# Other places for a projection, a gather, a down product and the first waits in a fused layer

## The chip, the cores and the metric

One NeuronCore of a Trainium2 chip runs the kernel. The metric is the device time of one execution in microseconds (us). The engines are TensorE (PE; its weight loads are PEld), VectorE (DVE), ScalarE (ACT), GpSimd (POOL) and SyncE (SP), which issues most transfers. Each works through its own queue in order and waits on semaphores.

## The reference

One transformer layer over x of 4 x 1024 tokens with 256 features, all in float32:

```
n = layernorm(x)
q, k, v = n @ q_w, n @ k_w, n @ v_w            # 16 heads of 16
s = q k^T / 4 - slope[head] * |i - j|          # causal
x = x + softmax(s) v @ o_w
y = layernorm(x)
e = argmax(y @ centroids.T); alpha = sigmoid(<y, centroids[e]>)
z = layernorm(y) * ln_g[e] + ln_b[e]
x = x + y + alpha * (relu(z @ w1[e] + b1[e]) @ w2[e] + b2[e])
```

Each token goes through one of 8 experts with an inner width of 1024.

## The kernel before

The 4096 tokens are cut into 8 chunks of 512. The program has four parts, and each engine has its instructions for them written out in order; semaphores alone tie the engines together.

**Chunks.** For each chunk, PE turns the normalised rows (line 1604), multiplies by wq and wk (line 1961) and by wv (line 1948). ACT copies the turned rows (line 946 for the first chunk, 950 later) and splits q and k into three bf16 parts with DVE (`residual_part`, line 1272) and POOL; SP stores the parts. DVE takes the statistics of the next rows (line 1213) and normalises them. Before the first product PE waits until all three weights have arrived, on one semaphore, `weights_in`.

**Groups.** 16 groups of four heads (four groups to each batch entry of two chunks). A group has 12 steps; `STEPS` gives each its half of the queries and its 128 keys. The steps 0 to 3 have 512, 384, 256 and 128 columns of queries, the steps 4 to 8 have 512, and the steps 9 to 11 have 384, 256 and 128: those are the narrow steps. In each step PE makes the scores for the exponentials of this group (line 1705) and the values product of two steps earlier (line 1724), and four score chunks of the next group (line 1684), of which DVE takes the row maxima (lines 1242 and 1245). The score chunks and all small jobs share three banks of PSUM, in the order that `ring_jobs` lists: a job waits until the consumer of the job three places ahead of it is done.

From group 4 on, the chunks whose attention is done go through four stages in the same groups, an even group and the odd one behind it for each stage. `chunk_in(n, stage)` says which chunk that is; the names are `one` (even), `two` (odd), `three` (even), `four` (odd). In the even group PE turns the attention's rows in the steps 7 and 9 (`turn_attention`, copied by ACT in `copy_at`, line 975), and projects the first half of the chunk by wo in step 11 (`project`, line 1755). In the odd group it projects the second half in step 1. DVE adds each half to x in `residual` (line 1333), in the steps 0 and 2 of the odd group ahead of these steps' maxima, and takes the row statistics in step 3 (line 1339). Then follow the second and third norm, the affinities, the choice of the expert and the places in the lists. Chunks 0 to 5 go this way, in the groups 4 to 15.

**The end of attention.** Group 15 has no next group, so it has no score chunks. In its steps lie the jobs that choose the first three tiles of 128 tokens (`FIRST_JOBS`), and POOL gathers their rows (`gather_first`, line 835) in the steps 9 and 10; `attention_out` (line 818), which PE's turning of chunk 6 waits for, stands behind it in step 10. Behind group 15 the chunks 6 and 7 are projected, the last output is turned (`turn_output`), the remaining lists are made, and the three first tiles run between these jobs: `up_first` (line 2010), `turn_inner_first`, `down_first` (line 2027). `down_first(k, 0)` and `(k, 1)` are the two halves of one product. ACT stores packed tokens (line 1102); VectorE's choice of the experts of chunk 7 waits for the store of chunk 5, whose buffer it uses.

**Tiles.** A loop over 36 tiles: up (line 2091), turning, down (line 2101).

## Time and profile before

| | us |
|---|---|
| runs, median of 3 | 947.86 (946.99 to 948.75) |
| profiled execution | 950.27 |
| its span, first to last instruction | 948.5 |
| TensorE busy | 908.2 |
| VectorE busy | 637.9 |
| ScalarE busy | 532.4 |
| GpSimd busy | 447.3 |

Of the span, the chunks take from 10 to 112 us, the groups from 112 to 628, the end of attention to 683, the loop of tiles the rest. A busy share is an average over all of these, so the waits are read stretch by stretch: each row of a timeline names in brackets how long the engine was idle before it and what released it. Matmul records of one line that follow one another are merged, and their count is behind the x; a float32 matmul has two records.

### The profile page before, as it was taken

Reading aid. Unit: us, or ns where it says so; the run is one execution under the profiler, and the core shown is the slowest. Engines: PE = TensorE matmul, PEld = TensorE weight load, DVE = VectorE, ACT = ScalarE, POOL = GpSimd, SP = SyncE. Lnnn points to the kernel's source line nnn. Section 1 sums busy time; section 2 is a strip of 40 time slices with the busy share of each in tenths; the row PEclk is TensorE's granted clock in tenths of the full one; section 3 lists DMA queues with packets and bytes.
Section 4 is the critical chain, followed back from the end, with each engine's and each line's share of the span. In section 5 each row is a group of like instructions: output and inputs, shape, how many; then the busy total and the mean of one; then the engine's idle time right before and its main releaser. Section 6 shows DMA issues by size and latency. Waiting matters only on the chain.

```text
span 948.5 us, 19173 instructions
## 1 busy us (share of the span) xinstructions
PE 908.2 (96%) x6079; PEld 544.1 (57%) x6080; DVE 637.9 (67%) x2066; ACT 532.4 (56%) x912; POOL 447.3 (47%) x757
## 2 busy tenths in 40 slices
PE   8999999999999999999999999988999999999998
PEld 4655533333343444433433443455699999999997
DVE  4578788889888888888788888437544344434443
ACT  3554567667666666667567567645543444344342
POOL 4544422332257576667676685756322232232221
PEclk9999999999999999999999999999999999999999
DMA  7887556533652663455446423799211111111100
GB/s 241 193 244 145 150 67 70 69 38 37 87 70 41 97 69 60 78 69 78 80 50 97 82 29 73 252 337 284 91 48 51 40 53 52 49 41 51 45 23 4
DMA packets 68031, 88.57 MB, mean 93 GB/s; under 512 B 9916, under 2 KB 52271, under 8 KB 67763
## 3 DMA queue, kind: packets, MB, share of 16 engines
q1 hardware_dynamic: 60852, 71.36, 38.9%
q0 software_dynamic: 4992, 12.61, 4.5%
q10 hardware_dynamic: 2112, 3.68, 1.4%
q8 instruction: 38, 0.62, 0.3%
q14 instruction: 37, 0.30, 0.1%
HBM read 63.88 MB, written 26.10 MB: 95 GB/s over the span
## 4 chain that ended last, share of the span: by engine, by line
PE 80%; DVE 12%; POOL 2%; issue 2%; DMA 2%; ACT 1%; POOLq 0%; ACTq 0%; DVEq 0%
PE ps L2091 14%; PE ps L2101 13%; PE ps L1684 13%; PE ps L1724 13%; PE ps L1705 10%; DVE ps L1242 6%; PE ps L1961 5%; PE ps L1604 4%; PE ps L1755 2%; PE ps L1948 2%; DVE mx L1245 2%; DMA packed_tokens<-arena 2%; PE ps L2027 1%; DVE st L1339 1%; DVE arena L1227 1%
## 5 line engine op out<-in xcount | busy, mean ns | idle before, releaser
L1024 ACT ACTIVATE arena<-ps 128x1024 f32<-128x1024 f32 (+3 forms) x384 | 295.7, 813 | 113.3 <-PE ps L1705 111.5
L1242 DVE CUSTOM_DVE_ANT_0 ps<-ps,mask_home 128x512 f32<-128x512 f32 (+3 forms) x512 | 240.8, 513 | 39.2 <-PE ps L1684 36.9
L1684 PE MATMUL ps<-arena 99*128 99x512 bf16 (+3 forms) x768 | 229.1, 330 | 17.9 <-DVE mx L1242 10.4
L1684 PEld LDWEIGHTS ps<-arena 99*128 99x128 bf16 x768 | 73.0, 96 | 206.0 <-DVE mx L1242 84.7
L1705 PE MATMUL ps<-arena 102*128 102x512 bf16 (+3 forms) x768 | 188.1, 326 | 0.1
L1245 DVE TENSOR_REDUCE mx<-ps 128x1 f32<-128x512 f32 x256 | 165.6, 686 | 31.6 <-PE ps L1684 29.6
L1724 PE MATMUL ps<-arena 128*32 128x512 f32 (+3 forms) x1536 | 163.6, 498 | 0.0
L826 POOL TENSOR_SCALAR_AFFINE_SELECT arena<-arena 128x512 f32<-128x512 f32 x128 | 81.4, 636 | 151.0 <-ACT arena L1024 150.0
L2091 PEld LDWEIGHTS ps<-arena 128*128 128x128 f32 x1152 | 134.3, 192 | 1.9
L2091 PE MATMUL ps<-arena 128*128 128x128 f32 x1152 | 134.4, 275 | 0.0
L2101 PE MATMUL ps<-arena 128*128 x576 | 130.3, 379 | 0.0
L1176 ACT ACTIVATE arena<-ps,tabT 128x128 f32<-128x128 f32 x144 | 41.0, 368 | 149.0 <-PE ps L2091 149.0
L908 POOL DMA_INDIRECT arena<-packed_tokens,ids x36 | 37.5, 1041 | 171.2 <-DVE arena L1583 157.3
L2101 PEld LDWEIGHTS ps<-arena 128*128 128x128 f32 x576 | 106.6, 190 | 13.1
L1563 DVE TENSOR_SCALAR arena<-ps,tabT 128x128 f32<-128x128 f32 x144 | 40.6, 344 | 94.4 <-PE ps L2091 94.3
L1705 PEld LDWEIGHTS ps<-arena 102*128 102x128 bf16 x768 | 68.5, 98 | 33.7 <-ACT arena L1024 4.4
L1242 DVE DVE_READ_ACCUMULATOR2_ANT mx<- 128x1 f32 x512 | 71.9, 140 | 0.0
L1184 ACT COPY arena<-arena 128x2048 f32 x36 | 68.3, 1900 | 4.2 <-DMA packed_tokens<-arena 2.2
L1604 PE MATMUL ps<-identF,arena 128*128 128x128 f32 x417 | 63.8, 275 | 6.5 <-POOL arena L818 3.2
L1961 PE MATMUL ps<-arena 128*128 128x512 f32 x128 | 62.5, 610 | 2.0 <-ACT arena L946 2.0
L1724 PEld LDWEIGHTS ps<-arena 128*32 128x32 f32 x1536 | 30.2, 108 | 57.3 <-issue 40.2
L1604 PEld LDWEIGHTS ps<-identF,arena 128*128 128x128 f32 x417 | 49.2, 141 | 17.2 <-POOL arena L818 3.7
(216 smaller groups left out, 937.9 us busy)
## 6 DMA issues: line engine op xcount, KB each, us to landing
arena<-qk_parts SPq DMA_DIRECT2D x192, 128.0 KB
arena<-in_L_ffn_w_dram SPq DMA_DIRECT2D x16, 1024.0 KB, 11.8
qk_parts<-arena SPq DMA_DIRECT2D x32, 384.0 KB, 3.7
arena<-in_L_attn_x_dram SPq DMA_DIRECT2D x14, 512.0 KB, 5.0
packed_tokens<-arena SPq DMA_DIRECT2D x5, 1026.0 KB, 8.9
packed_tokens<-arena ACTq DMA_DIRECT2D x3, 1026.0 KB, 6.5
arena<-mrows SPq DMA_DIRECT2D x96, 4.0 KB, 1.7
b2r<-in_L_ffn_b_dram SPq DMA_DIRECT2D x1, 1024.0 KB
```

Source lines behind the costliest of these rows:

```text
L826: pool.affine_select(out=block_cols, in_=block_cols, pattern=[[0, HG], [1, P]], compare_op=ALU.is_ge, fill=0.0, base=0, channel_multiplier ...
L1024: act.activation(probs[s % 3][:, 2 * p:2 * p + 2, c:], ps[:, 2 * p:2 * p + 2, c:], ACT.Exp).then_inc(exp_s, 1)
L1184: act.copy(first[:, u], w_cols[:, bass.ds(e * EACH, DC * F)]).then_inc(first_s, 1)
L1242: dve.tensor_tensor_reduce(src, src, maskF[:, HALF - w:], 1.0, LOW, ALU.add, ALU.max, dst).then_inc(max_s, 1)
L1245: dve.tensor_reduce(dst, src, AX, ALU.max).then_inc(max_s, 1)
L1604: return pe.transpose(dst, src, identF[0:rows, 0:rows])
L1684: pe.matmul(ps[:, score_bank(n, s, h), 0:chunk_cols(s)], q_aug[u][0:KS, t // 4, h, (t % 4) * P:(t % 4 + 1) * P], k_aug[u][0:KS, h, c * HAL ...
L1705: mm = pe.matmul(ps[:, h, c:], k_aug[u][0:KE, h, kt * P:(kt + 1) * P], q_aug[u][0:KE, half, h, c:], start=True, stop=not (s in DIAG and st ...
L1724: mm = pe.matmul(ps[32 * h:32 * h + 32, 6, c:], v_grp[u][:, kt, h, :], probs[s % 3][:, h, c:], start=(kt == 0), stop=(s in (3, NS - 1)))
L1961: mm = pe.matmul(ps[:, 2 + i, :], wqkv[:, i // 2, c, m:m + P], xnT[:, f, c], start=(c == 0), stop=(c == DC - 1))
L2091: mm = pe.matmul(ps[:, 1 + b // 4, b % 4 * P:(b % 4 + 1) * P], first[:, u, c * F + b * P:c * F + (b + 1) * P], eT[:, u, c], start=(c == 0) ...
L2101: mm = pe.matmul(ps[:, 5 + u, 0:D], hT[:, b], w_cols[:, bass.ds(e * EACH + (DC * F + b * D), D)], start=(b == 0), stop=(b == FC - 1))
```

## The change

Four places are touched.

At the start there is one semaphore for each weight, and ACT makes a copy of one column as soon as `onesB` is set, into a tile that is written anew later.

In the groups, the attention's rows are turned in the steps 3 and 5 of the even group, and copied by ACT at the head of the steps 4 and 6; the two halves of the projection stand in the steps 10 and 11 of the even group; the residual of the first half stands ahead of the maxima of step 11, that of the second in step 0 of the odd group. The list of ring jobs changes with it.

In group 15, POOL's first two gathers move from the steps 9 and 10 to 10 and 11. Behind it the last values product comes ahead of the projection, and the last output is turned between the two halves of chunk 6's projection; its copy on ACT and its reciprocals on DVE move up with it.

Among the first tiles, `down_first(0, 0)` stands ahead of the last chunk's ranks instead of behind them.

The diff, without the ring's list, which changes as PE's code does:

```
-        weights_in = sem("weights_in")
+        weights_in = [sem(f"weights_in{i}") for i in range(3)]
...
@@ gpsimd, group
-                    if is_last and s in (9, 10):
-                        gather_first(s - 9)
+                    if is_last and s in (10, 11):
+                        gather_first(s - 10)
...
@@ scalar
-                    if s in (8, 10) and one is not None:
-                        copy_at(one, s // 10)
+                    if s in (4, 6) and one is not None:
+                        copy_at(one, s // 6)
...
+            act.wait_ge(ones_s, 1)
+            act.copy(affT[:, 0:1], onesB[:, 0:1])
             copy_xt(1, 0)
...
             copy_o(NG - 1, 1)
+            copy_turned(NG - 1, 1)
             copy_rank(CH - 3)
-            copy_turned(NG - 1, 1)
...
@@ vector
+                        if one is not None and s == NS - 1 and h == -1:
+                            residual(one, 0)
                         if two is not None:
-                            if s in (0, 2) and h == -1:
-                                residual(two, s // 2)
+                            if s == 0 and h == -1:
+                                residual(two, 1)
...
             residual(CH - 2, 0)
+            sum_reciprocals(NG - 1, 1)
             residual(CH - 2, 1)
-            sum_reciprocals(NG - 1, 1)
...
@@ tensor
-            pe.wait_ge(weights_in, 16 * 3)
...
-                    if s == 1 and two is not None:
-                        project(two, 1)
...
-                    if s in (7, 9) and one is not None:
-                        turn_attention(one, s // 8)
+                    if s in (3, 5) and one is not None:
+                        turn_attention(one, s // 5)
...
+                    if s == 10 and one is not None:
+                        project(one, 0)
...
                         if one is not None:
-                            project(one, 0)
+                            project(one, 1)
...
+                    if k == w == 0:
+                        pe.wait_ge(weights_in[2], 16)
...
+                    if k == 0:
+                        pe.wait_ge(weights_in[i // 2], 16)
...
             values(NG - 1, 0, NS - 2)
+            values(NG - 1, 0, NS - 1)
             project(CH - 2, 0)
-            values(NG - 1, 0, NS - 1)
+            turn_output(NG - 1, 1)
             project(CH - 2, 1)
...
             turn_first(0)
-            turn_output(NG - 1, 1)
...
             fill_list(CH - 3)
+            down_first(0, 0)
             rank(CH - 1)
             count_rows()
-            down_first(0, 0)
             down_first(0, 1)
```

PE at the end of group 8 and the beginning of group 9, before: the last values product of step 10, step 11 with its scores for the exponentials (L1705), score chunks (L1684) and values product (L1724), the first half of the projection (L1755), and step 0.

```order
L1724 MATMUL ps<-arena 32x512 x4
L1684 MATMUL ps<-arena 128x512
L1705 MATMUL ps<-arena 128x128 x2
L1684 MATMUL ps<-arena 128x128 x2
L1705 MATMUL ps<-arena 128x128 x2
L1684 MATMUL ps<-arena 128x128
L1724 MATMUL ps<-arena 32x384 x4
L1684 MATMUL ps<-arena 128x128
L1755 MATMUL ps<-wo_home,arena 128x256 x4
L1705 MATMUL ps<-arena 128x512 x2
```

The same place after, where all line numbers of PE's part are 3 higher:

```order
L1727 MATMUL ps<-arena 32x512 x4
L1687 MATMUL ps<-arena 128x512
L1758 MATMUL ps<-wo_home,arena 128x256 x4
L1708 MATMUL ps<-arena 128x128 x2
L1687 MATMUL ps<-arena 128x128 x2
L1708 MATMUL ps<-arena 128x128 x2
L1687 MATMUL ps<-arena 128x128
L1727 MATMUL ps<-arena 32x384 x4
L1687 MATMUL ps<-arena 128x128
L1758 MATMUL ps<-wo_home,arena 128x256 x4
L1708 MATMUL ps<-arena 128x512 x2
```

A first half of the projection has come in ahead of step 11, and the row that stands behind step 11 is now the second half, which stood in step 1 of group 9.

POOL in the steps 9 to 11 of group 15, before: causal selects (L826), the gather of the first tile (L835), `attention_out` (L818).

```order
L826 AFFINE_SELECT arena<-arena 128x4x128 x2
L835 DMA gat<-packed_tokens,ids 128x513
L826 AFFINE_SELECT arena<-arena 128x4x128
L818 TENSOR_TENSOR arena<-turned,rec 128x4x64
L835 DMA mask_home<-packed_tokens,ids 128x513
```

And after:

```order
L826 AFFINE_SELECT arena<-arena 128x4x128 x3
L818 TENSOR_TENSOR arena<-turned,rec 128x4x64
L835 DMA gat<-packed_tokens,ids 128x513
L826 AFFINE_SELECT arena<-arena 128x4x128
L835 DMA mask_home<-packed_tokens,ids 128x513
```

The gather has moved behind `attention_out`.

PE around the ranks of the last chunk, before: the end of `fill_list` (L1809), `rank` (L1790 to L1794), `count_rows` (L1816), the expert's number (L1992) and the first matmul of `down_first(0, 0)` (L2027).

```order
L1809 MATMUL ps<-row_hot,col_hot 128x128
L1790 MATMUL ps<-cumB,onesB 128x32
L1792 MATMUL ps<-ohB,onesB 128x24
L1792 MATMUL ps<-ohB,onesB 128x16
L1792 MATMUL ps<-ohB,onesB 128x8
L1794 MATMUL ps<-ohB,beforeB 128x32
L1816 MATMUL ps<-onesB,cumB 8x1
L1992 TENSOR_LOAD tile_tab
L1992 ISA x2
L2027 ISA
L2027 MATMUL ps<-arena 128x256
```

And after:

```order
L1812 MATMUL ps<-row_hot,col_hot 128x128
L2000 TENSOR_LOAD tile_tab
L2000 ISA x2
L2035 ISA
L2035 MATMUL ps<-arena 128x256
L2035 ISA
L2035 MATMUL ps<-arena 128x256
L2035 ISA
L2035 MATMUL ps<-arena 128x256
L2035 ISA
L2035 MATMUL ps<-arena 128x256
L1793 MATMUL ps<-cumB,onesB 128x32
```

The four matmuls of the first half of the down product stand ahead of the rank.

## Rows read from the trace of the kernel before

**Rows 1.** The page: busy time of each engine, its share of the span, instructions.

```profile
PE 908.2 (96%) x6079; PEld 544.1 (57%) x6080; DVE 637.9 (67%) x2066; ACT 532.4 (56%) x912; POOL 447.3 (47%) x757
```

**Rows 2.** Timeline of the start: start, us, engine, line, operation, count, idle before <-releaser.

```profile
8.14 1.28 ACT L946 ACT_TABLE_LOAD   x1 [8.00 <-PE ps L1604]
...
8.20 0.69 DVE L1317 COPY arena<-ps 128x512 f32<-128x512 f32 x1 [0.53 <-PE ps L1604]
...
9.44 0.58 ACT L946 COPY arena<-ps 128x512 f32<-128x512 f32 x1
...
10.17 8.80 PE L1961 MATMUL ps<-arena 128*128 128x512 f32 x16 [2.00 <-ACT arena L946]
```

**Rows 3.** Timeline, second chunk and start of the third, DVE, ACT and PE.

```profile
22.35 1.41 DVE L1213 BATCH_NORM_STATS2 st<-arena 128x6 f32<-128x256 f32 x4 [1.93 <-DMA arena<-in_L_attn_x_dram]
...
32.70 1.08 ACT L950 COPY arena<-ps 128x512 f32<-128x512 f32 x2
...
34.33 7.03 PE L1961 MATMUL ps<-arena 128*128 128x512 f32 x16
```

**Rows 4.** Timeline, step 11 of group 8 and step 0 of group 9.

```profile
394.21 0.23 PE L1684 MATMUL ps<-arena 99*128 99x128 bf16 x1 [0.38 <-DVE mx L1245]
...
395.22 1.95 PE L1755 MATMUL ps<-wo_home,arena 128*128 128x256 f32 x8
...
397.00 0.60 PE L1705 MATMUL ps<-arena 102*128 102x512 bf16 x2
...
397.30 0.69 DVE L1333 TENSOR_TENSOR arena<-ps,arena 128x512 f32<-128x512 f32 x1 [1.32 <-PE ps L1755]
```

**Rows 5.** Timeline, steps 1 to 4 of group 9.

```profile
401.79 1.89 PE L1755 MATMUL ps<-wo_home,arena 128*128 128x256 f32 x8
...
403.79 0.69 DVE L1333 TENSOR_TENSOR arena<-ps,arena 128x512 f32<-128x512 f32 x1 [1.31 <-PE ps L1755]
...
406.86 0.23 PE L1684 MATMUL ps<-arena 99*128 99x128 bf16 x1 [0.38 <-DVE mx L1242]
...
408.63 0.82 PE L1684 MATMUL ps<-arena 99*128 99x384 bf16 x2 [0.16 <-DVE mx L1242]
```

**Rows 6.** Timeline, steps 9 and 10 of group 15, the last.

```profile
622.92 1.09 ACT L1024 ACTIVATE arena<-ps 128x512 f32<-128x512 f32 x2
...
623.51 1.34 POOL L835 DMA_INDIRECT gat<-packed_tokens,ids  x1 [0.31 <-issue]
...
626.15 0.65 PE L1604 MATMUL ps<-identF,arena 128*128 128x128 f32 x4 [1.77 <-POOL arena L818]
```

**Rows 7.** Timeline, turning and projecting the last chunk behind group 15.

```profile
634.32 0.39 ACT L969 COPY turned<-ps 128x272 f32<-128x272 f32 x1 [0.52 <-PE ps L1604]
...
635.74 1.09 PE L1604 MATMUL ps<-identF,arena 128*128 128x128 f32 x8 [1.46 <-POOL arena L818]
...
636.44 1.07 ACT L975 COPY arena<-ps 128x512 f32<-128x512 f32 x2
...
637.56 3.72 PE L1755 MATMUL ps<-wo_home,arena 128*128 128x256 f32 x16 [0.73 <-ACT arena L975]
```

**Rows 8.** Chain that ended last (start, us, what): the store, the loop's first matmuls.

```profile
636.93 15.80 DMA packed_tokens<-arena
...
683.46 3.57 PE ps L2091 x32
```

**Rows 9.** Timeline, the first down products and their neighbours.

```profile
654.68 0.19 PE L1790 MATMUL ps<-cumB,onesB 128*128 128x32 bf16 x1 [2.38 <-DVE cumB L536]
...
655.62 5.40 PE L2027 MATMUL ps<-arena 128*128 x16 [0.56 <-issue]
...
663.76 0.15 DVE L1516 COPY count_col<-ps 8x1 f32<-8x1 f32 x1 [2.19 <-PE ps L1823]
...
667.99 3.72 PE L2027 MATMUL ps<-arena 128*128 x16 [0.55 <-ACT arena L1131]
```

**Rows 10.** Windows: stretch, length, busy us per engine, PEclk, DMA share, GB/s.

```profile
657.00:658.00 1.00, 1.00 (x4) 0.73 (x3) 1.00 (x4) 0.47 (x2) 1.00 (x2) 0.50 0.56 188
```

More of the change, by code:

```diff
@@ L110, in ring_jobs @@
                 yield "maxima", n, 1
-            if s == 1 and two is not None:
-                yield "proj", two, 1
             if s == OUT_TURN[1] and n > 0:
@@ L120, in ring_jobs @@
                 yield "maxima", n + 1, 0
-            if s in (7, 9) and one is not None:
-                yield "at", one, s // 8
+            if s in (3, 5) and one is not None:
+                yield "at", one, s // 5
             if s == OUT_TURN[0]:
@@ L128, in ring_jobs @@
                 yield "affT", two, 0
+            if s == 10 and one is not None:
+                yield "proj", one, 0
             if s == 10 and is_last:
@@ L132, in ring_jobs @@
                 if one is not None:
-                    yield "proj", one, 0
+                    yield "proj", one, 1
                 if two is not None:
@@ L140, in ring_jobs @@
     yield "proj", CH - 2, 0
+    yield "out", NG - 1, 1
     yield "proj", CH - 2, 1
     yield "rank", CH - 3, 0
-    yield "out", NG - 1, 1
     yield "at", CH - 1, 0
@@ L586, in _ @@
             for i, w in enumerate((wq, wk, wv)):
-                sp.dma_start(wqkv[:, i], w.rearrange("(c p) n -> p c n", p=P)).then_inc(weights_in, 16)
+                sp.dma_start(wqkv[:, i], w.rearrange("(c p) n -> p c n", p=P)).then_inc(weights_in[i], 16)
             load_x(0, 1)
@@ L1381, in group @@
             def group(n, u):
-                two, three, four = (chunk_in(n, stage) for stage in range(1, 4))
+                one, two, three, four = (chunk_in(n, stage) for stage in range(4))
                 for s in range(NS):
@@ L1892, in group @@
                         turn_maxima(n, 1)
-                    if s == 1 and two is not None:
-                        project(two, 1)
                     if s == OUT_TURN[1] and n > 0:
@@ L1902, in group @@
                         turn_maxima(n + 1, 0)
-                    if s in (7, 9) and one is not None:
-                        turn_attention(one, s // 8)
+                    if s in (3, 5) and one is not None:
+                        turn_attention(one, s // 5)
                     if s == OUT_TURN[0]:
@@ L1910, in group @@
                         affinity(two)
+                    if s == 10 and one is not None:
+                        project(one, 0)
                     if s == 10 and is_last:
```

## The prediction

> **What bounds the kernel now.** I read the busy shares first: TensorE (PE) works 96% of the span and no other engine comes near [rows 1]. So a step is worth something only where TensorE waits, or runs at its lower clock, and the task is to find those places and ask which of them the change touches. There are four.
>
> The start: ScalarE (ACT) begins its first copy with a table load of 1.28 us, the copy ends at 10.02, and TensorE stands 2.00 us for it [rows 2]. A little later, in the second chunk, VectorE (DVE) waits 1.93 us for a load of x [rows 3].
>
> The attention groups that carry a chunk: TensorE's waits are short there, 0.38 us here and 0.16 there, nearly always on VectorE's maxima, while VectorE in turn waits 1.32 and 1.31 us for the two halves of a projection [rows 4, 5]. Both engines are close to the limit, so moved work is not free work.
>
> The last group: 1.77 us wait on GpSimd's attention_out [rows 6], then 1.46 and 0.73 us before and after the rows of the last chunk are turned [rows 7].
>
> The stretch between attention and the loop of tiles: the chain runs through a store of packed tokens of 15.80 us [rows 8]. When it lands, VectorE picks the last chunk's experts, and TensorE has stood 2.38 us for them; then the first down product takes 5.40 us for 16 records where the same form later takes 3.72 [rows 9], because the granted clock is 0.50, the lower of its two levels, after that idle stretch [rows 10]. From 683.46 on the loop is back-to-back matmuls [rows 8] and the change leaves it alone.
>
> **The change part by part.** The sum is made against the profiled execution, 950.27 us, of which the span is 948.5; the median of the runs is 947.86, 2.41 below it, and I carry the difference over unchanged.
>
> *Start.* The new one-column copy makes ScalarE load its table while it waits for data anyway. Its first real copy then runs from 8.14 for 0.58 us, VectorE's half ends at 8.89 [rows 2], and with the 0.15 us that lie between 10.02 and 10.17 TensorE starts at 9.04: 1.13 us earlier. That does not all survive. VectorE's statistics of the third chunk hang on a load [rows 3], and behind them in its queue stand the second chunk's residual parts, and ScalarE's copies behind those; this chain does not move with TensorE. ScalarE's last copy ends at 32.70 + 1.08 = 33.78, and TensorE takes it up at 34.33 [rows 3]: 0.55 us of slack is what TensorE can gain if the chain stays. Ends 0 (the chain is tighter than it looks) and 1.13; I take 0.55. The split of the weights' semaphore I cost at nothing: no row shows a wait on the weights, and the copies cover it. With that cover gone it would be worth at most the 0.15 us after the copy.
>
> *Even groups, six of them.* Turning the rows of the attention moves from steps 7 and 9 to 3 and 5: the same matmuls. Its two ScalarE copies, 0.58 us each for this form [rows 2], now stand ahead of the exponentials of steps 4 and 6, and in step 6 behind the copy of the ranks as well; the score rows that take over the ring's banks wait for them. Bounds 0 and 0.58 for each; ScalarE is half idle, so I take 0.1 us each. The second half of the projection comes over from the odd group: 395.22 to the next instruction at 397.00 is 1.78 us. Step 11 changes its wait. Its third score chunk used to wait 0.38 us for the last maximum of step 10; its bank now holds the first half of the projection, so it waits for VectorE's residual: 397.30 less the matmuls' end at 397.00 is 0.30, plus 0.61 of the 0.69 us, about 0.9, less some 0.4 us of score work that TensorE has meanwhile. That is 0.5 to 0.6 for 0.38 [rows 4]. Queued behind this residual on VectorE are the four maxima of step 11, which TensorE meets next; they are the shortest of all steps. Cost of the even half: 1.78 + 0.2 + 0.2 = 2.2, less what the steps 7 to 9 take back now that they are shorter, some 0.2: 2.0 us.
>
> *Odd groups.* The projection leaves step 1, by its row 0.06 us shorter than the other half: about 1.73 us. With it goes VectorE's wait of 1.31 us and the second residual (0.61) from this stretch, the first one stays where it was [rows 5]. So VectorE, which is the limit in these four narrow steps, loses 1.9 us of its way, about as much as TensorE. TensorE's wait of 0.38 in step 3 stays, the short one in step 2 (about 0.3) goes, and the one in step 4 (0.16 and what lies inside the 0.82) grows by about 0.2, since the row statistics now stand closer ahead of it. Saving: 1.73 + 0.3 = 2.0 us; bounds 0.7 (only a residual's worth) and 2.4.
>
> *A pair.* 2.0 less 2.0 is nothing, six times: the heart of the change is a wash, with 0.5 us either way per pair, 3 us in all.
>
> *Last group.* GpSimd's first gather (1.34 us) now stands behind attention_out instead of ahead. The causal select before it needs the exponentials, which end at 622.92 + 1.09 = 624.01; today it starts only when the gather ends, at 624.85. So attention_out and TensorE behind it come 0.8 us earlier, of the wait of 1.77 [rows 6]. The gather itself starts some 2 us later; its rows are turned only after the projection of the chunk before the last, which lies ahead of the wait at 635.74 [rows 7]. Turning the last output ahead of the second half of the projection makes the 1.46 us wait vanish, but ScalarE still runs copy, rank, and scaling in a row, 634.32 to 636.44 [rows 7], before the copies that the last projection waits for; that row can start some 0.3 us earlier beyond the 0.8. So 1.1 us together, bounds 0.5 and 2.2 (both waits).
>
> *The first down product.* Today: wait 2.38, rank, then 16 records in 5.40 us. After: half of them, 3.72 / 2 = 1.86 us, run inside the wait, and only the other half follows the rank. If that keeps the clock at its upper level, TensorE saves 1.86 + 1.68 = 3.5 us here. VectorE cannot follow so far: it waits 2.19 us for TensorE at 663.76 [rows 9], and no more than that can be given back through it; the stores and the last expert's tiles go through TensorE and ScalarE and can use the whole. I take 3.2, bounds 1.5 (the clock falls all the same) and 3.5.
>
> *Sum.* 0.55 + 0 + 1.1 + 3.2 = 4.9 us: 945.4 profiled, **943.0** on the median.
>
> The clock in that stretch deserves a second look. The rows show 0.50 right after TensorE had stood for 2.38 us [rows 9, 10], so filling the gap should keep the level. The Trainium skill (TensorE: Matmul & The Clock Gate, Part 1) says that the monitor's beat runs freely and is not tied to the kernel, so that the same code loses a different number of matmuls at half clock from run to run. By that rule the dip may stay or move, and the sum would be 3.2.
>
> **The rivals.** *The dip or the store stays.* What speaks for it: TensorE still has short idle stretches before the first down product, and the store may not land earlier, since the weight loads that share the DMA engines start about 2.6 us earlier (the 0.8, and one half of a projection, 1.78) when the last values product runs ahead of it. Against: the store takes 15.80 us under load now already, and half the gap is filled. The dip costs 1.7 us, the store 1.1; either gives 944.1 to 944.7, both 945.8.
>
> *The pairs lose.* Both ScalarE copies cost their whole 0.58 us and nothing is recovered: +0.5 us per pair, 3 in all, 946.0. For it: a bank of the ring is now held by ScalarE's copy in the narrowest steps. Against: the exponentials of these steps have had slack.
>
> *The pairs gain.* VectorE's second residual sits in a step with short maxima, and the odd groups save 2.4 us: -0.4 per pair, 940.6.
>
> *Slower.* VectorE bounds the odd group's opening for good: its chain residual, maxima, statistics sets the time and its wait of 1.31 us turns into other waits. Then only the moved residual, 0.7 us, comes back while the even group pays 2.0: +1.3 per pair, 7.8 in all, 950.8. It decides against the change from a saving of less than about 1.2 us per odd group. Against it: 1.31 us of VectorE's own time there is plainly waiting for the projection [rows 5].
>
> **How the numbers follow.** Forecast 943.0: 0.45. Dip or store stays: 0.20, of which a quarter ends within 0.2%. Pairs lose: 0.13, within. Pairs gain: 0.15. Slower: 0.07. A measurement tells 0.2%, 1.9 us, from no change, so faster means below 945.96: 0.45 + 0.15 + 0.15 = 0.75; within 0.2%: 0.05 + 0.13 = 0.18; slower 0.07. The range 940.2 to 946.4 holds all but the slower case and the tails.
>
> **What would show it.** Right: TensorE's first projection at about 9.0; from the third chunk on only about half a microsecond ahead; a pair of groups as long as before, with a longer even group and an odd one shorter by 2 us; the score chunk of step 11 waiting on the residual; attention_out ahead of the gather; the first down product in two pieces at full clock, and the loop of tiles starting about 5 us earlier. Wrong: a pair that changes by over 0.5 us, a granted clock of 0.50 still standing around 655, or the store's landing as the last thing that everything waits for.

## The result and the profile after

| | before | changed |
|---|---|---|
| median of 11 runs, us | 948.38 (946.99 to 949.36) | 946.29 (945.49 to 947.48) |
| profiled execution, us | 950.27 | 946.48 |
| its span, us | 948.5 | 944.7 |
| TensorE busy, us | 908.2 | 906.3 |

The ratio is 0.9975, 95% interval 0.9967 to 0.9984: the change gains 2.1 us where 4.9 were forecast, 946.29 against the predicted 943.0. The two profiled executions differ by 3.8 us, more than the medians. Two later sessions with the same two kernels, below, gave 0.9996 and 0.9994. So there are two questions: where the profile's gain fell short of 4.9, and why most executions don't show even what the profile shows.

The page's busy line of the changed kernel, which answers to [rows 1]:

```profile
PE 906.3 (96%) x6079; PEld 543.4 (58%) x6080; DVE 638.4 (68%) x2066; ACT 531.8 (56%) x913; POOL 448.5 (47%) x757
```

The start in the changed kernel, TensorE's timeline, answers to [rows 2, 3] (in PE's part lines are 3 to 8 higher than before):

```profile
8.97 7.13 PE L1968 MATMUL ps<-arena 128*128 128x512 f32 x16 [0.78 <-DVE arena L1319]
21.44 7.13 PE L1968 MATMUL ps<-arena 128*128 128x512 f32 x16 [1.00 <-ACT arena L950]
33.18 7.13 PE L1968 MATMUL ps<-arena 128*128 128x512 f32 x16 [0.28 <-ACT arena L950]
```

The first projection starts at 8.97 instead of 10.17 and takes 7.13 us instead of 8.80: the half-clock stretch of the first chunk is missing too. At the third chunk 1.15 us of the lead are left.

Group 8, step 11, into group 9, TensorE, answers to [rows 4, 5]:

```profile
392.40 1.89 PE L1758 MATMUL ps<-wo_home,arena 128*128 128x256 f32 x8
395.15 0.23 PE L1687 MATMUL ps<-arena 99*128 99x128 bf16 x1 [0.45 <-DVE arena L1335]
396.16 1.95 PE L1758 MATMUL ps<-wo_home,arena 128*128 128x256 f32 x8
401.60 0.28 PE L1687 MATMUL ps<-arena 99*128 99x256 bf16 x1 [0.36 <-DVE mx L1244]
```

Both halves of the projection stand in group 8, and the third score chunk waits 0.45 us for the residual (L1335), as the prediction had it. Groups 14 and 15 are another matter. TensorE at the opening of group 15 in the changed kernel:

```profile
602.37 0.50 PE L1708 MATMUL ps<-arena 102*128 102x384 bf16 x2
603.20 0.50 PE L1708 MATMUL ps<-arena 102*128 102x384 bf16 x2 [0.34 <-ACT arena L1024]
...
604.74 0.39 PE L1708 MATMUL ps<-arena 102*128 102x256 bf16 x2 [0.30 <-ACT arena L1024]
...
607.12 0.85 PE L1727 MATMUL ps<-arena 128*32 128x384 f32 x8 [0.38 <-POOL arena L826]
```

And ScalarE there:

```profile
601.21 1.94 ACT L1024 ACTIVATE arena<-ps 128x1024 f32<-128x1024 f32 x2 [3.47 <-PE ps L1708]
603.03 0.25 ACT L956 COPY mrows<-ps 48x128 bf16<-48x128 bf16 x1
603.18 1.50 ACT L1024 ACTIVATE arena<-ps 128x768 f32<-128x768 f32 x2
604.57 0.58 ACT L962 COPY arena<-ps 128x512 f32<-128x512 f32 x1
605.04 1.09 ACT L1024 ACTIVATE arena<-ps 128x512 f32<-128x512 f32 x2
```

From 601.21 to 606.1 ScalarE works without a pause, and TensorE and GpSimd wait for its exponentials. In before it was ScalarE that waited there, behind the projection in step 1 (TensorE's row, then ScalarE's):

```profile
602.87 1.99 PE L1755 MATMUL ps<-wo_home,arena 128*128 128x256 f32 x8
```

```profile
605.12 1.09 ACT L1024 ACTIVATE arena<-ps 128x512 f32<-128x512 f32 x2 [1.03 <-PE ps L1705]
```

Group 15 has no next group and no score chunks. Taking the projection out of its opening makes it shorter only until the exponentials set its length; how much that is stands below.

The first down product in the changed kernel, TensorE, answers to [rows 6 to 9]:

```profile
625.84 0.66 PE L1608 MATMUL ps<-identF,arena 128*128 128x128 f32 x4 [0.98 <-POOL arena L818]
...
651.51 1.99 PE L2035 MATMUL ps<-arena 128*128 x8
653.34 0.18 PE L1793 MATMUL ps<-cumB,onesB 128*128 128x32 bf16 x1
...
653.65 1.99 PE L2035 MATMUL ps<-arena 128*128 x8
655.48 1.88 PE L2018 MATMUL ps<-arena,eT_first 128*128 x4
...
659.57 1.98 PE L2018 MATMUL ps<-arena,eT_first 128*128 x4 [1.03 <-issue]
...
679.53 3.73 PE L2098 MATMUL ps<-arena 128*128 128x128 f32 x32
```

The window that answers to [rows 10] (stretch, length, busy us of PE, PEld, DVE, ACT, POOL, PEclk, DMA share, GB/s):

```profile
655.00:660.00 5.00, 3.93 (x25) 2.25 (x25) 4.58 (x23) 4.47 (x11) 2.38 (x4) 1.00 1.06 369
```

The product runs in two pieces of 1.99 us at full clock, TensorE no longer waits 2.38 us, and the next up product starts at 655.48 instead of 660.86 (the row of L2010 behind the 5.40 us in before). But the loop of tiles starts at 679.53 against 683.30: of 5.4 us of lead, 3.8 are left. Most of the loss comes at once: the second half of that up product stands 1.03 us for issue, and starts at 659.57 against 663.66 in before, where it did not wait. A wait of 0.38 to 1.03 us stands at this place in all ten profiled executions with the moved product, here and below, and in none of the seven without it. The profile does not name what it waits for, and the prediction did not count it.

From there on all kernels are alike: every profiled execution, of every kernel below, took 266.9 to 267.1 us more than the start of its loop (946.48 - 679.53; 950.27 - 683.30). So a profiled time tells when its loop began.

### The profile page after: what moved, and what is told of

It reads as the page before. It is cut to its first block, busy times and chain, and to the rows that moved or that the text cites. A ratio compares the mean times of both kernels' runs of the same rounds, so it can differ in the third digit from the quotient of the medians.

```text
span 944.7 us, 19174 instructions
## 1 busy us (share of the span) xinstructions
PE 906.3 (96%) x6079; PEld 543.4 (58%) x6080; DVE 638.4 (68%) x2066; ACT 531.8 (56%) x913; POOL 448.5 (47%) x757
## 4 chain that ended last, share of the span: by engine, by line
PE 80%; DVE 12%; issue 2%; ACT 2%; SPq 1%; DMA 1%; POOL 1%; ACTq 0%; POOLq 0%; DVEq 0%
PE ps L2098 14%; PE ps L1727 14%; PE ps L1687 13%; PE ps L2108 13%; PE ps L1708 10%; DVE ps L1244 6%; PE ps L1608 4%; PE ps L1758 3%; PE ps L1968 3%; PE ps L1953 2%; DVE mx L1247 1%; PE ps L2018 1%; PE ps L2035 1%; DMA arena<-in_L_attn_x_dram 1%; DVE arena L1229 1%
## 5 line engine op out<-in xcount | busy, mean ns | idle before, releaser
L826 POOL TENSOR_SCALAR_AFFINE_SELECT arena<-arena 128x512 f32<-128x512 f32 x128 | 81.6, 638 | 148.8 <-ACT arena L1024 147.9
L733 POOL TENSOR_TENSOR arena<-arena 128x512 bf16<-128x512 f32 x32 | 36.8, 1159 | 41.2 <-ACT arena L1044 41.0
```

The lines of the kernel that those rows point to most:

```text
L826: pool.affine_select(out=block_cols, in_=block_cols, pattern=[[0, HG], [1, P]], compare_op=ALU.is_ge, fill=0.0, base=0, channel_multiplier ...
```

## The experiments

They ran in four sessions, each on one chip, with 25 to 35 executions of before beside them: median 949.84, 950.29, 948.12 and 949.38. A kernel has 12 executions unless said otherwise, and ratios stand against before of the same session. Intervals of differences between two other kernels are my own, by resampling their executions.

### Each part alone

The start alone:

```
-        weights_in = sem("weights_in")
+        weights_in = [sem(f"weights_in{i}") for i in range(3)]
...
+            act.wait_ge(ones_s, 1)
+            act.copy(affT[:, 0:1], onesB[:, 0:1])
             copy_xt(1, 0)
```

> Only the start of the change (one semaphore per weight, the early one-column copy); everything else as before. Theory: TensorE's lead of 1.05 us at the third chunk, which the changed kernel's trace shows, lasts to the end, because every wait behind it hangs on TensorE's own pace: 1.05 us faster than before, against the 0.55 of the prediction. Rival: the lead is used up by the store of packed tokens (15.80 us) or by VectorE's chain there, and the end comes no earlier: 0 to 0.2 us.

Measured: 950.08, ratio 1.0 (0.9985 to 1.0014). That is between 1.4 us faster and 1.3 slower, so neither the theory's 1.05 nor the rival's nothing is excluded. In its profiled execution the first projection began at 8.93, yet took 8.83 us: the half-clock stretch of the first chunk was still there, and at the third chunk 0.5 us of the lead were left (33.84 against 34.33, [rows 3]).

The profiles of all the kernels together say more than this run. With the edit at the start, in eleven profiled executions, the first maxima of the groups are turned at 112.55 to 114.29 us, 113.33 in the mean; without it, in six, at 114.18 to 114.57, 114.36 in the mean. So the edit brings about 1.0 us there. The half-clock stretch of the first chunk stands in all six without it and in two of the eleven with it.

The move inside the groups alone:

```
-            if s in (7, 9) and one is not None:
-                yield "at", one, s // 8
+            if s in (3, 5) and one is not None:
+                yield "at", one, s // 5
...
+            if s == 10 and one is not None:
+                yield "proj", one, 0
```

> Only the move inside the groups (rows turned in the steps 3 and 5, both halves of the projection in the even group). Theory: five pairs of groups cost 2.0 us in the even and give 2.0 us back in the odd group, and the last pair loses 1.5 us, since group 15 has no score chunks for a next group and its opening is bound by ScalarE's exponentials, not by TensorE: 1.5 us slower than before. The prediction's own step (six pairs alike): no change. Rival, ScalarE's copies cost 0.5 us in every pair: 3 us slower.

Measured: 952.39, ratio 1.0018 (1.0005 to 1.0032): slower, by 0.5 to 3.0 us. The theory's 1.5 fits, no change does not, and the rival's 3 stands at the edge.

The end of attention alone:

```
-                    if is_last and s in (9, 10):
-                        gather_first(s - 9)
+                    if is_last and s in (10, 11):
+                        gather_first(s - 10)
...
             project(CH - 2, 0)
-            values(NG - 1, 0, NS - 1)
+            turn_output(NG - 1, 1)
             project(CH - 2, 1)
```

> Only the moves at the end of attention (the gathers one step later, the last values product ahead of the projection, the last output turned between the halves of chunk 6's projection). Theory: attention_out comes 0.8 us earlier and the rest of the moves 0.3 to 0.5 us, and that reaches the end: 1.1 us faster. Rival: the first down product still waits for the choice of chunk 7's experts, which hangs on the store of packed tokens, so nothing of it arrives: 0 to 0.3 us.

Measured: 947.33, ratio 0.9969 (0.9956 to 0.9982): 1.7 to 4.2 us faster, more than the theory gave it. And its profiled execution, 950.53, is its slowest. TensorE there, between the packed stores and the loop:

```profile
669.53 3.69 PE L2011 MATMUL ps<-arena,eT_first 128*128 x8 [0.42 <-issue]
676.23 1.31 PE L1604 MATMUL ps<-identF,arena 128*128 128x128 f32 x10 [3.00 <-ACT arena L1125]
678.32 5.40 PE L2028 MATMUL ps<-arena 128*128 x16 [0.78 <-ACT arena L1131]
683.56 3.73 PE L2091 MATMUL ps<-arena 128*128 128x128 f32 x32
```

And ScalarE:

```profile
660.82 0.37 ACTq L1102 DMA_DIRECT2D packed_tokens<-arena  x1
...
671.99 3.70 ACT L1184 COPY arena<-arena 128x2048 f32 x2 [6.27 <-DMA packed_tokens<-arena]
675.60 0.58 ACT L1125 COPY arena<-ps 128x512 f32<-128x512 f32 x1
```

This is the wait that the prediction did not price. ScalarE stores the last packed tokens at 660.82. Its next long job, two copies of weights (L1184, `lay_first`) into the place that the store reads, waits 6.27 us for the store; behind these 3.70 us in its queue stands the copy (L1125) of the third first tile, for which TensorE stands 3.00 us. The product behind that takes 5.40 us for 3.72: half clock. TensorE had come to this place 4.6 us earlier than before did (669.53 against 674.18), and the loop began 0.3 us later.

The first down product alone:

```
             fill_list(CH - 3)
+            down_first(0, 0)
             rank(CH - 1)
             count_rows()
-            down_first(0, 0)
             down_first(0, 1)
```

> Only the first half of the first down product ahead of the last chunk's ranks. Theory: it fills 1.86 us of a wait of 2.38 us in every execution, of which VectorE's chain lets 1.5 us through, and takes away a half-speed stretch worth 1.7 us that only part of the executions of before have: between 1.5 and 3.2 us faster in the median, about 2.3, and the executions of this kernel lie closer together than those of before. The prediction's step: 3.2 us. Rival, the half-speed stretch costs nothing in the median: 1.5 us.

Measured: 948.18, ratio 0.9982 (0.9970 to 0.9994), 0.6 to 2.9 us faster, its executions 947.39 to 949.46 against 947.41 to 952.24 for before. They lie closer together, as the theory had it; its 2.3 and the rival's 1.5 both lie inside the interval, the 3.2 of the prediction outside.

### What the clock does

Before, and the half product made for nothing ahead of the ranks, with the whole product where it was:

```
             fill_list(CH - 3)
+            down_spare(0)
             rank(CH - 1)
```

> Before with four extra matmuls ahead of the last chunk's ranks: the first half of the first down product made for nothing (1.86 us, its result is written over), the whole product behind the ranks as before. No work leaves the path, so only the clock can gain. Theory: TensorE's idle wait of 2.38 us is what lets the clock fall at the first down product; with the wait filled the half-speed stretch there is gone, up to 1.7 us faster in the executions that had it, 1.0 to 1.7 in the median. Rival, the fall of the clock doesn't hang on this wait and comes at this place or another all the same: 0, or 0.2 us slower.

Measured: 948.89, ratio 0.9980 (0.9970 to 0.9990), 1.4 us faster by medians with more work done, as the theory had it. About 0.4 of it is not the clock: the filler asks for the expert's number too, and the wait of 0.56 us for issue ahead of the whole product [rows 9] is 0.16 now:

```profile
652.61 1.99 PE L2038 MATMUL ps<-arena 128*128 x8 [1.11 <-ACT arena L1131]
...
654.98 3.72 PE L2027 MATMUL ps<-arena 128*128 x16 [0.16 <-issue]
```

The window around that product, in before and then with the filler:

```profile
656.00:662.00 6.00, 6.00 (x19) 4.50 (x18) 5.20 (x23) 2.89 (x7) 3.14 (x4) 0.72 0.88 277
```

```profile
656.00:662.00 6.00, 6.00 (x36) 4.29 (x35) 5.14 (x24) 4.19 (x10) 3.38 (x5) 1.00 0.94 293
```

So the granted clock stays up in this profile where TensorE's wait is filled, and the mean clock of the filler's executions is 0.997 where that of before beside them is 0.995. Filling the wait with useless work brings nearly what the moved product brought in this kernel (1.7 us by medians). The executions of before agree: 124 of them, over the four sessions, by the mean granted clock of each.

| mean clock | executions | mean time, us |
|---|---|---|
| 0.997, 0.998 | 34 | 947.8 |
| 0.995, 0.996 | 64 | 949.7 |
| 0.992 to 0.994 | 26 | 951.5 |

Each such stretch at half clock costs about 1.7 us where nothing hides it (5.40 for 3.72), and the steps of the table are 1.9 and 1.8. Before's profiled execution, at 0.995, had two: one at 11 to 14 us, one at 656 to 659. Which waits bring one is not settled by the code. With the end moves alone TensorE waited 0.96 and 0.53 us ahead of the first down product, which then took 3.72 us; in a kernel shown further down, e14, it waited 0.96 and 0.51, and then:

```profile
651.96 0.19 PE L1793 MATMUL ps<-cumB,onesB 128*128 128x32 bf16 x1 [0.96 <-DVE cumB L536]
...
652.86 6.75 PE L2035 MATMUL ps<-arena 128*128 x16 [0.51 <-issue]
```

This agrees with the rule of the Trainium skill (TensorE: Matmul & The Clock Gate, Part 1) that the monitor runs freely of the kernel, so that one and the same code loses differently from run to run. Here it meant 1.7 us, or 3.0 (6.75 less 3.72), or nothing. Those two kernels differ ahead of this place, but the start shows the same within equal code: behind TensorE's wait of 0.78 us the clock was at half in two of the eleven executions. Nor does the length of a wait tell: behind 1.60 us ahead of the last chunk's projection (e10, below) it stayed up.

### The pairs, one against six

The changed kernel with chunk 5's projection alone in its old places:

```
-                    if s == 10 and one is not None:
+                    if s == 10 and one is not None and one < CH - 3:
                         project(one, 0)
...
+                    if s == 1 and is_last:
+                        project(CH - 3, 1)
```

> The changed kernel with the projection of chunk 5 alone (groups 14 and 15) back in its old places: first half in step 11 of group 14, second half in step 1 of group 15, the residuals with them. Theory: group 15 has no score chunks for a next group and ScalarE's exponentials bound its opening, so the second half of the projection costs nothing there and 1.8 us in group 14: 1.5 us faster than the changed kernel, and the waits of 0.34, 0.30 and 0.38 us on ScalarE and GpSimd at the opening of group 15 are gone. Rival: the lead is taken back by attention_out on GpSimd in step 11, 0 to 0.3 us.

With the whole move inside the groups undone:

> The changed kernel with the whole move inside the groups undone (rows turned in the steps 7 and 9, projection halves in step 11 and in step 1 as in before); the start, the end of attention and the first down product as changed. Theory: five of the six pairs are a wash, so this is as fast as the changed kernel with the last pair alone undone, within 0.3 us: 1.5 us faster than the changed kernel. Rival: the move costs in every pair (alone it measured 2.5 us slower than before): 2.5 us faster than the changed kernel and 1 us faster than with the last pair alone undone.

And the changed kernel beside them:

> The changed kernel itself once more, beside the same executions of before as the next three, so that they can be read against it. Theory: the chip takes TensorE's clock to its half level for some 3.4 us, worth 1.7 us, in one to five places of an execution of before and in fewer of the changed kernel, so the difference of the medians depends on how many each draws: 2 to 4 us faster than before, and at equal mean clock (TensorE at 0.998 or more) 1.5 to 2 us faster. Rival, the clock has no part in it: 2.1 us again, and no relation between an execution's clock and its time.

Measured: the changed kernel 950.08, ratio 0.9996 (0.9981 to 1.0011), outside the 2 to 4 us of the theory and short of the rival's 2.1; the last pair undone 947.44, 0.9976 (0.9962 to 0.9991), 2.6 us below the changed kernel (0.3 to 4.3); all pairs undone 948.55, 0.9982 (0.9969 to 0.9994), 1.5 us below it (3.0 below to 0.4 above). The last two can't be told apart (all pairs undone is from 0.9 faster to 2.7 slower), and the theory at equal clock (1.5 to 2 us) can't be told from so few executions. The medians are blurred by the end of the program; the groups themselves repeat closely. From the turning of the first maxima (L1694 before, at 114.45) to TensorE's turning of what attention_out wrote (626.15, [rows 6]), and to the maxima at 569.75, in the first step of group 14, where the last pair begins (times of before):

| kernel | to 569.75 | to 626.15 |
|---|---|---|
| before | 455.30 | 511.70 |
| start alone / first down alone / filler | 455.25 / 455.29 / 455.29 | 511.66 / 511.70 / 511.69 |
| end alone | 455.26 | 510.88 |
| pairs alone | 455.50 | 513.32 |
| changed, three executions | 455.42 to 455.51 | 512.44 to 512.54 |
| changed, last pair's projection undone | 455.52 | 511.65 |
| changed, all pairs undone | 455.30 | 510.90 |

The move costs 1.6 us: 0.2 in five pairs together, 1.4 in the last. Its two groups can be read apart at the first scores of group 15 (L1705 before, at 599.45): us from 569.75 to there, and from there to 626.15.

| kernel | group 14 | group 15 |
|---|---|---|
| before | 29.70 | 26.70 |
| pairs alone | 31.78 | 26.04 |
| changed, all pairs undone | 29.69 | 25.91 |
| changed, last pair's projection undone | 29.96 | 26.17 |
| changed, three executions | 31.76 to 31.78 | 25.24 to 25.26 |

Group 14 pays 2.1 us, as forecast for an even group; group 15 gives back 0.7 where 2.0 were forecast. The projection alone is 1.8 paid and 0.9 given back. The other half microsecond is 0.26 or 0.27 in each group, with only the turning of the rows and its copies moved. The three waits shown above for group 15's opening (0.34, 0.30 and 0.38 us) are gone with the projection back; one of 0.70 us on GpSimd's part of the maxima (L757), 0.24 in before, stands ahead of it. The gathers behind attention_out give 0.8 (511.70 less 510.88), as forecast.

With all pairs undone the lead at 626 us is 1.6 us larger than the changed kernel's, and it is lost at the same place as above. TensorE:

```profile
667.59 3.70 PE L2016 MATMUL ps<-arena,eT_first 128*128 x8 [0.48 <-issue]
674.31 2.40 PE L1606 MATMUL ps<-identF,arena 128*128 128x128 f32 x10 [3.03 <-ACT arena L1127]
676.86 5.40 PE L2033 MATMUL ps<-arena 128*128 x16 [0.16 <-ACT arena L1133]
682.10 3.73 PE L2096 MATMUL ps<-arena 128*128 128x128 f32 x32
```

The changed kernel beside them, ScalarE and then TensorE:

```profile
662.09 0.37 ACTq L1104 DMA_DIRECT2D packed_tokens<-arena  x1
...
671.99 3.70 ACT L1186 COPY arena<-arena 128x2048 f32 x2 [4.96 <-DMA packed_tokens<-arena]
```

```profile
670.97 3.69 PE L2018 MATMUL ps<-arena,eT_first 128*128 x8 [0.42 <-issue]
676.22 1.31 PE L1608 MATMUL ps<-identF,arena 128*128 128x128 f32 x10 [1.55 <-ACT arena L1127]
678.32 5.15 PE L2035 MATMUL ps<-arena 128*128 x16 [0.78 <-ACT arena L1133]
683.30 3.73 PE L2098 MATMUL ps<-arena 128*128 128x128 f32 x32
```

The loop begins at 683.30, to the hundredth where it began before, although TensorE was 3.2 us ahead at 670.97.

### Taking the store out of the way

ScalarE's work for the third first tile ahead of the wait for the stores, in the changed kernel:

```
+            copy_first(2, 0)
+            rectify_first(2, 0)
             for f in range(2):
                 act.wait_ge(pk_out[f], 16 * CH // 2)
             lay_first(0, 0)
             lay_first(1, 1)
-            copy_first(2, 0)
-            rectify_first(2, 0)
```

> The changed kernel with one more edit on ScalarE: its copy and its rectifying for the third first tile stand ahead of the wait for the packed stores and of the two 1.85 us copies of weights that follow this wait, instead of behind them. Theory: the last store of packed tokens lands at about 670 to 672 us however early it is issued (issued at 665.37 it took 7.2 us, at 660.8 it took 11.2), so the lead of the moved down product is turned into a wait of TensorE for ScalarE, 1.55 us in one execution of the changed kernel, and the clock then falls behind that wait, 1.7 us more. With the order swapped both go: 1.5 to 3 us faster than the changed kernel's 950.08. Rival: the wait only moves on to the gathered tile or to the loop's first weights, which hang on the same store: 0 to 0.5 us.

The same in the kernel with all pairs undone, and in before:

> The same swap on ScalarE, in the kernel with the start, the end of attention and the first down product as changed but with the move inside the groups undone. Without the swap its trace showed TensorE 1.6 us further ahead at attention_out than the changed kernel and then a wait of 3.03 us for ScalarE and two half-speed stretches behind it. Theory: the swap removes the wait of 3.0 us and 1.7 us of clock: 3 to 4.7 us faster than without it in executions that had both, about 945 in the median. Rival as above, the gathered tile hangs on the same store: 1 us faster than without the swap.

> The same swap on ScalarE alone, in the kernel before. There TensorE came to this place at 677.7 and ScalarE's copies of weights, from 672.54 on, were done at 676.24, so nothing waited. Theory: the store bounds only kernels that come earlier: 0, within 0.3 us of before at equal clock. Rival: the swap is a gain of its own wherever it stands, 1 us or more, and then what it brings in the other kernels says nothing of the store.

Measured: in the changed kernel 945.81, ratio 0.9973 (0.9962 to 0.9983); without the pairs 944.27 (8 executions), 0.9964 (0.9951 to 0.9976); in before 948.59, 1.0008 (0.9996 to 1.0020). The swap is worth nothing where TensorE comes late. Undoing the pairs, with the swap in both kernels, is worth 1.5 us (3.0 faster to 0.1 slower), which fits the 1.6 above. The 950.08 of the first expectation is of another chip, so its 1.5 to 3 us are read below. So is the kernel of the second without the swap; by the ratios (0.9982 there) the swap brought it some 1.7 us, and its median fits the "about 945". For its worth in the changed kernel, all on one chip, and with the down product put back:

> The changed kernel as it is, so that the next two are read against it on one chip. Theory: 1.5 to 2 us faster than before where few of its executions have a half-speed stretch behind TensorE's wait for ScalarE at about 674 us, and no faster than before where most have one; between 946 and 950 us. Rival: 2.1 us faster on any chip.

> The changed kernel with the first half of the first down product back behind the last chunk's ranks; all else as changed. Theory: the moves at the end of attention bring the ranks 1.3 to 2.6 us earlier already (alone they brought the first up product of the second tile to 656.31, the moved down product alone to 656.76, before 660.86), and both run into the same store, which lands at 670 to 672 us; so the two gains don't add, and this is 0 to 1 us slower than the changed kernel. The prediction's step: 3.2 us slower.

> The changed kernel with ScalarE's two copies of weights and their wait for the stores behind its work for the third first tile, on the same chip as the changed kernel itself. Theory: what the store takes from the changed kernel is the wait on ScalarE (1.55 us in one execution, none in another) and the half-speed stretch behind it (1.7 us): 0.7 to 3 us faster than the changed kernel, more the more of its executions have the wait, and a mean clock at least as high. Rival, its lead over the changed kernel between the earlier sessions came from the chip alone: within 0.3 us of it.

Measured: changed 948.55, ratio 0.9994 (0.9982 to 1.0006), which excludes the rival's 2.1 us; down product put back 948.77, 0.9986 (0.9974 to 0.9997); with the swap 946.47, 0.9972 (0.9960 to 0.9984). The swap takes 2.1 us off the changed kernel (0.5 to 3.4). Its slowest execution is 947.67, where the changed kernel reaches 951.10, and its mean clock is 0.999 against 0.997. Putting the down product back costs 0.2 us (from 1.3 faster to 1.8 slower): the 3.2 us of the prediction are excluded, the theory's 0 to 1 fits.

The order after the swap, ScalarE and then TensorE:

```profile
672.86 0.58 ACT L1127 COPY arena<-ps 128x512 f32<-128x512 f32 x1 [5.93 <-PE ps L2018]
...
676.27 3.70 ACT L1186 COPY arena<-arena 128x2048 f32 x2
```

```profile
670.79 3.69 PE L2018 MATMUL ps<-arena,eT_first 128*128 x8 [0.41 <-issue]
674.32 0.60 PE L1608 MATMUL ps<-identF,arena 128*128 128x128 f32 x4
...
679.91 3.73 PE L2098 MATMUL ps<-arena 128*128 128x128 f32 x32
```

ScalarE now waits for TensorE, not for the store, and TensorE goes through: 9.12 us from 670.79 to the loop, where the execution above took 12.33 from 670.97.

Last, that kernel without the pairs, with one more wait filled:

```
             turn_attention(CH - 1, 1)
+            keep_busy(10)
             project(CH - 1, 0)
```

> The kernel with the swap and without the move inside the groups, and ten transposes made for nothing (about 1.3 us) in TensorE's wait of 1.59 us ahead of the last chunk's projection, behind which one execution showed a half-speed stretch from 636 to 640. Theory: the clock falls behind TensorE's waits of a microsecond and more, so this takes away one place where it can fall: up to 1.7 us in the executions that had it, 0.5 in the median, and a higher mean clock. Rival: the fall doesn't hang on this wait: 0, or some tenths slower where the transposes end after the copies that the projection waits for.

Measured: 943.73 (6 executions), ratio 0.9954 (0.9941 to 0.9968): 4.4 us below before by medians, the fastest kernel here by its ratio. Against the same kernel without the filler it is 0.5 us (2.2 faster to 0.5 slower), which is unclear, and the mean clock was not higher (0.998 against 0.999). TensorE's next wait in it is already another one that hangs on the store, the gathered tile:

```profile
672.72 0.44 PE L1606 MATMUL ps<-identF,arena 128*128 128x128 f32 x2 [0.36 <-DMA arena<-packed_tokens,ids]
```

## Why the prediction fell short

In the profile of the result's session 4.9 us became 3.8. At attention_out the changed kernel led by 0.3 us, at the end of the lists ahead of the first down product (652.08 before, 651.43) by 0.65 where the sum had 1.65, and the product added 3.1 of its 3.2. The pairs took 1.6 us before that, counted as 0, and the start brought half a microsecond more than its 0.55. In the medians 2.1 us were left, and in two later sessions 0.2 and 0.8, where the first down product failed as well.

**The first down product (forecast 3.2 us).** Over the sessions this is the step that failed most. Its near part held: two pieces of 1.99 us, no 0.50 of clock, the wait of 2.38 filled. What failed is the sentence that "the stores and the last expert's tiles go through TensorE and ScalarE and can use the whole". They can't: ScalarE's queue holds the weights' copies behind the last packed store and, behind those, a copy that TensorE needs. In before, ScalarE and then TensorE at that place:

```profile
672.54 3.70 ACT L1184 COPY arena<-arena 128x2048 f32 x2 [2.23 <-DMA packed_tokens<-arena]
```

```profile
677.71 0.60 PE L1604 MATMUL ps<-identF,arena 128*128 128x128 f32 x4
```

The copy behind ScalarE's row ended at 676.78; the room was 0.9 us. In the profiled execution of the changed kernel the store happened to land early (the copies began at 669.65) and 3.1 of the 3.2 us came through. Of the two later ones, one did not wait there either (the copies began at 669.21), and in the other TensorE waits 1.55 us and the clock falls behind that wait. Measured inside the changed kernel the product is worth 0.2 us, and the swap, which removes the wait, 2.1. This rival was in the prediction, as the dip or the store that stays, at 944.1 to 945.8 and 0.20; its mechanism came nearest, but with the wrong store: I looked at the one that VectorE waits for (15.80 us [rows 8]), not at the last.

**End of attention (1.1 us).** The mechanism was right where it was worked out: attention_out 0.8 us earlier in every trace that has the edit, and in the changed kernel's first profile 0.3 more until the lists end, 1.1 as forecast. Alone it gains 1.7 to 4.2 us, more than forecast; its trace shows the last ranks at 651.84 instead of 654.68. It and the down product both run into the same store, and the sum added their gains. That they don't add is likely but not shown: the product is worth 1.7 us alone and 0.2 inside the changed kernel, with intervals (0.6 to 2.9, and up to 1.8) that overlap.

**Six pairs alike (0).** The balance of an even and an odd group held for five: 0.2 us together, inside the half microsecond that each was allowed. The last odd group is group 15, with no score chunks, where ScalarE's exponentials set the pace; without the projection it became 0.7 us shorter and not 2.0. The miss is 1.4 us, the last pair's share of the 1.6. The prediction named group 15's lack of score chunks nowhere in its sum. The rival by which the pairs lose had the sign, 3 us, and at 946.0 the nearest time of all, but its cause, ScalarE's copies in every pair, did not show: that time is luck.

**Start (0.55, bounds 0 and 1.13).** The profiles give about 1.0 at the first maxima, within the bounds: the chain of loads that was to hold TensorE to 0.55 moved along. The later marks repeat within 0.1 us from there to 626 us, so the lead lasts that long. Alone it does not show in the time, and what it is worth at the end stays open.

**From the profile to the median.** The 2.41 us between before's profiled execution and its median were carried over "unchanged". In part they are likely the very half-clock stretch that the change was to remove, so that its removal was counted in full against a median of executions that had fewer of them. This is argued: before's profile has a mean clock of 0.995, its median in that session, 948.38, lies nearer to the table's 947.8 (0.997 and 0.998) than to its 949.7, but the clocks of that session's other executions of before are not on record. The sum of the trace, 3.8 us, stood against 2.1 in the medians.

The sign was right in the first session (ratio below 0.998), the forecast 3.3 us too low, its range just wide enough. Over the three sessions the changed kernel gained 2.1, 0.2 and 0.8 us by medians, and only the first gain is clear of the noise: a small gain that the next wait decides.

## What to carry to other kernels

When a stall on the critical engine is filled, look next at every queue that the engine's later waits go through: a copy behind a wait for a store made 3 us of lead worth nothing in one execution, and swapping two blocks in ScalarE's queue gave 2.1 us back in the median. Check whether the first and the last of a row of like steps have the same neighbours. And measure a clock stretch over many executions before it is put into a sum: one profile shows it or doesn't.

## What the hardware showed unexpectedly

The last packed store, 1026 KB, took from its issue to ScalarE's start behind it 7.2 us in before, issued at 665.37; with the end moves alone 11.2, issued at 660.82; with all pairs undone 11.4, issued at 658.70; and in three executions of the changed kernel 9.1, 8.1 and 9.9, issued at 660.54, 661.13 and 662.09. Other transfers keep the DMA engines busy then (a share of 1.06 from 655 to 660 in the changed kernel). So issuing it 6.7 us earlier made it land 2.5 us earlier, and up to 1.8 us came from the execution alone, twice the room of 0.9 us. In the twelve profiled executions in which ScalarE waits for it, ScalarE's copies behind it began at 669.2 us or later, though it was issued from 658.70 on.

The granted clock fell at 9 to 14, 626 to 630, 635 to 640, 652 to 662 and 673 to 682 us in one profile or another, each time at or behind waits of TensorE, and in the changed kernel's first profile nowhere before the loop ended. At the start those waits were of 0.78 us (two executions of eleven) and 2.00 us (six of six).
